# Graph attention layers: the weighted one-hot matrices formed for three chunks at a time

## The chip, the cores and the metric

The kernel runs on one core of one Trainium2 chip, as one program. The time is the device time of one execution in microseconds (us). Five engines of the core take part: TensorE (PE, its weight loads PEld), VectorE (DVE), ScalarE (ACT), GpSimd (POOL) and SyncE (SP).

## What is computed

A network of four graph blocks on 1250 nodes with 128 features and 21250 directed edges. Only the third block matters here: five layers of graph attention with two heads. In one layer, cut to what matters:

```python
edge_emb = edge_attr_full @ ew.T + eb
xw = x @ W
xj = xw[src].reshape(-1, H, D) + edge_emb.reshape(-1, H, D)
xi = xw[dst].reshape(-1, H, D)
alpha = leaky_relu(einsum(xi, att_i) + einsum(xj, att_j), 0.2)
amax = segment_max(alpha, dst)
ea = exp(alpha - amax[dst])
denom = segment_sum(ea, dst)
msg = xj * (ea / (denom[dst] + EPS))[..., None]
out = segment_sum(msg, dst).mean(axis=1) + b
```

The edges are those given and one self loop per node.

## The kernel before

The nodes lie in ten tiles of 128 (T = 10), padded to 1280. An early stage sorts the edges by the tile of their target and cuts them into 186 chunks of 128 edges (CH = 186), each chunk with targets in one tile alone. Partition p of a chunk is one edge. For each edge `g.rec` holds its target's number within the tile (column R_DLO), its 16 attributes and a column of ones; `g.idx` holds the row of its source node.

The third block is `block2` (L1740). It calls `attention` (L1267) once a layer, with `bias` None, so that the flag `raw` (L1281) is always true and the branches under `not raw` never run. Then it runs a finishing part (from L1762 on) that divides by the denominators and applies the layer's weights. A barrier of all engines stands between the two.

One call of `attention` does this, engine by engine:

- **SyncE** stores the node rows `g.h` to the table `node_rows` in device memory, in two DMAs (L1528).
- **GpSimd**, as soon as both are stored, issues 186 indirect DMAs, one per chunk (L1541): each takes a column of 128 row numbers of `g.idx` and brings 128 rows of 128 numbers into a slot of `ring`, which has 84 slots. It waits for the landing of the gather eight before, and from chunk 84 on for the chunk whose slot it takes to be summed. This stream starts at the layer's beginning and goes on beside everything below.
- **TensorE and VectorE** meanwhile look up the logits of all edges (L1340, L1424, L1431), and find each target's largest logit with running maxima along the sorted edges (L1451, L1452, L1460, L1463; `reset` and `carry_on` mark where a target's edges end). VectorE subtracts it (L1477) and **ScalarE** takes the exponential into `g.logits` (L1510), which signals `weights`. ScalarE also copies the attributes of six chunks at a time behind the gathered rows (L1503), so that a slot of `ring` has 145 columns.
- **TensorE** clears its eight banks with products of zeros (L1367).
- **The one-hot stage.** For each chunk and head VectorE forms a 128x128 matrix: `lane` (1 to 128 along the free dimension) compared with the edge's target number, times the edge's weight of that head, in one instruction whose two scalars are columns with one value per partition (L1487). `hot` has eight slots (HOTS = 8), each with both heads; for chunk c VectorE waits until chunk c - 8 is summed, and signals `hots` after the second head. TensorE waits for `hots`, for the gather's landing and for the attributes, and adds two products, one per head, of the one-hot and the slot of `ring` to the target tile's columns of the banks (L1383). In float32 the trace holds each of them as two matmul records, so four a chunk. It signals `summed` after each chunk. Where a chunk's sums go is read from `g.offsets` into registers, twelve chunks at a time.

The order on each engine is written out by hand; nothing is planned at run time. Semaphores that the change touches: `hots`, `summed`, `weights`.

Two earlier stages are used for comparison. In block 0, VectorE forms one-hots of four chunks at a time with instructions of two inputs (L724, L725, L726), in front of the products at L751 and L752, while GpSimd scatters the sorted edges with an indirect DMA per chunk (L685). Line 724 is:

```python
dve.tensor_tensor(hot_s[:, u], lanes, rec2[:, cols, 1].unsqueeze(2).broadcast_to(wide), ALU.is_equal)
```

L1052 is an operation of the same kind over all ten tiles, in a normalisation.

Of the kernel before, what the change touches and what calls it, by code (L numbers as in the profile page):

```python
# [36 lines left out]
LANES = 8  # L37
HOTS = 8
STEP = 145
# [60 lines left out]
def graph_kernel(nc, a, out):  # L100
# [29 lines left out]
    assert T % 2 == 0 and KEYS <= P  # L130
    assert D + NA == STEP and -(-T // PER_BANK) * 512 <= HEAD and SLOTS % RING == 0

# [1133 lines left out]

def attention(g, name, H, F, weights_, bias, logit_terms, last_layer=False):  # L1267

# [11 lines left out]
    HG = H * G  # L1280
    raw = bias is None  # L1281
    SLOTS = g.SLOTS
    bank = [g.ps[:, 512 * k:512 * k + 512] for k in range(8)]
    names = ("folded", "scores", "rows", "rows_copied", "stored", "dve", "split", "looked", "masked", "logits", "edge_rows",
             "scan0", "row0", "carry0", "carry0_turned", "scan1", "row1", "carry1", "carry1_turned", "maxima", "max_turned",
             "shifted", "weights", "hots", "act_side", "summed", "reduced")
    q = {n: g.sem(f"{name}_{n}") for n in names}
# [8 lines left out]
    left = lot.take([P, 3, NB, S])  # L1296
    if raw:
        hot = lot.take([P, HOTS, H, P])
    else:
        hot = lot.take([P, HOTS, 1, P])  # L1300
        msg = lot.take([P, HOTS, HF + H])
    masked = lot.take([P, 2, WIDTH])
# [5 lines left out]
    lg = g.logits  # L1308
    rows = bank[0:4]

# [3 lines left out]
    with nc.Block(name=name) as block:  # L1314
        @block.tensor
        def _(pe):
# [6 lines left out]
            mm.then_inc(q["scores"], 1)  # L1323
            if not raw:
                for t in range(T):
                    if t >= 4:
                        pe.wait_ge(q["rows_copied"], t - 3)
                    pe.matmul(rows[t % 4][:, 0:HF], g.hT[:, t * P:(t + 1) * P], weights_[:, 0:HF],
                              start=True, stop=True).then_inc(q["rows"], 1)

            pe.sem_inc(q["masked"], 2)
# [37 lines left out]
            for r in range(0, CH, 2 * RING):  # L1369
                n = min(2 * RING, CH - r)  # L1370
                _, packed = nc.values_load_multi_w_load_instructions(
                    g.offsets[0:1, r // 2:(r + n) // 2], engines=[mybir.EngineType.PE], min_val=0,
                    max_val=(g.HEAD + 1) * last_at, skip_runtime_bounds_check_because="a sum of at most T - 1 tile widths")
                for c in range(r, r + n):
                    pair = packed[(c - r) // 2]
                    at = nc.s_assert_within((pair >> 11) & (g.HEAD - 1) if c % 2 else pair & (g.HEAD - 1), 0, last_at,
                                            skip_runtime_bounds_check_because="a sum of at most T - 1 tile widths")
                    pe.wait_ge(q["hots"], c + 1)
                    if raw:
                        landed(pe, c)  # L1380
                        pe.wait_ge(q["act_side"], c // RING + 1)
                        for hd in range(H):
                            mm = pe.matmul(g.ps[:, bass.ds(at + hd * g.HEAD, STEP)], hot[:, c % HOTS, hd, :], ring[:, c % SLOTS, :],  # L1383
                                           start=False, stop=True, skip_group_check=True)
                    else:
                        pe.wait_ge(q["act_side"], c + 1)
                        mm = pe.matmul(g.ps[:, bass.ds(at, HF + H)], hot[:, c % HOTS, 0, :], msg[:, c % HOTS, :],
                                       start=False, stop=True, skip_group_check=True)
                    mm.then_inc(q["summed"], 1)

        @block.vector
        def _(dve):
# [4 lines left out]
            found = bank[6][:, 0:NB * S].rearrange("p (b s) -> p b s", b=NB)  # L1397
            if bias is not None:
                last = dve.tensor_tensor(left[:, 0], found, bias[:, HF:HF + S].unsqueeze(1).broadcast_to([P, NB, S]), ALU.add)
            else:  # L1400
                last = dve.tensor_copy(left[:, 0], found)
            c.step(last)
            ends_of = ((slice(0, HALF), 0, slice(0, H)), (slice(HALF, P), 1, slice(H, S)))
# [9 lines left out]
            last.then_inc(q["split"], 1)  # L1413
            if not raw:
                for t in range(T):
                    dve.wait_ge(q["rows"], t + 1)
                    dve.tensor_tensor(g.wide[:, t, 0:HF], rows[t % 4][:, 0:HF], bias[:, 0:HF], ALU.add).then_inc(q["rows_copied"], 1)

            with dve.Fori(0, GROUPS // 2) as i:
# [58 lines left out]
            last.then_inc(q["shifted"], 1)  # L1478

            dve.wait_ge(q["weights"], 1)  # L1480
            for ch in range(CH):
                k = ch % HOTS
                if ch >= HOTS:
                    dve.wait_ge(q["summed"], ch - HOTS + 1)
                if raw:
                    for hd in range(H):
                        last = dve.tensor_scalar(hot[:, k, hd, :], g.lane[:], g.rec[:, ch, R_DLO:R_DLO + 1], lg[:, ch, hd:hd + 1],  # L1487
                                                 ALU.is_equal, ALU.mult)
                    last.then_inc(q["hots"], 1)
                else:  # L1490
                    dve.tensor_scalar(hot[:, k, 0, :], g.lane[:], g.rec[:, ch, R_DLO:R_DLO + 1], None, ALU.is_equal)
                    landed(dve, ch)
                    dve.tensor_tensor(msg[:, k, 0:HF].rearrange("p (h f) -> p h f", h=H),
                                      ring[:, ch % SLOTS, 0:HF].rearrange("p (h f) -> p h f", h=H),
                                      lg[:, ch, 0:H].unsqueeze(2).broadcast_to([P, H, F]), ALU.mult).then_inc(q["hots"], 1)

        @block.scalar
        def _(act):
            def attributes(r):
                if (r + 1) * RING > SLOTS:  # L1500
                    act.wait_ge(q["summed"], (r + 1) * RING - SLOTS)
                at = r * RING % SLOTS
                act.copy(ring[:, at:at + RING, D:STEP], g.rec[:, r * RING:(r + 1) * RING, R_ATTR:R_ATTR + NA]).then_inc(q["act_side"], 1)  # L1503

            act.activation(warm, g.ones[:, 0:1], ACT.Exp)
            if raw:
                for r in range(SLOTS // RING):
                    attributes(r)
            act.wait_ge(q["shifted"], 1)
            act.activation(lg[:, :, 0:H], lg[:, :, 0:H], ACT.Exp).then_inc(q["weights"], 1)  # L1510
            if raw:
                for r in range(SLOTS // RING, CH // RING):
                    attributes(r)
            else:
                act.wait_ge(q["weights"], 1)
                for ch in range(CH):
                    if ch >= HOTS:
                        act.wait_ge(q["summed"], ch - HOTS + 1)
                    act.copy(msg[:, ch % HOTS, HF:HF + H], lg[:, ch, 0:H]).then_inc(q["act_side"], 1)

        @block.sync
        def _(sp):
            held = g.h if raw else g.wide[:, :, 0:HF]
            for n in range(2):
                ts = slice(n * T // 2, (n + 1) * T // 2)
                if not raw:
                    sp.wait_ge(q["rows_copied"], (n + 1) * T // 2)
                sp.dma_start(g.table.rearrange("(t p) d -> p t d", p=P)[:, ts, :], held[:, ts, :]).then_inc(q["stored"], 16)  # L1528
            if last_layer:
                sp.wait_ge(q["shifted"], 1)  # L1530
                sp.dma_start(g.arena[:, 0:2 * T * g.NP].bitcast(F32), g.counts_d).then_inc(g.counts_back, 16)

        @block.gpsimd
        def _(pool):
            pool.wait_ge(q["stored"], 32)
            for ch in range(CH):
                if ch >= LANES:
                    landed(pool, ch - LANES)
                if ch >= SLOTS:
                    pool.wait_ge(q["summed"] if raw else q["hots"], ch - SLOTS + 1)  # L1540
                pool.indirect_dma_start(ring[:, ch % SLOTS, 0:D], None, g.table,  # L1541
                                        bass.IndirectOffsetOnAxis(ap=g.idx[:, 0, ch:ch + 1], axis=0)).then_inc(got[ch % LANES], 16)
# [197 lines left out]
def block2(g):  # L1740
# [10 lines left out]
    for l in range(L):  # L1751
        w_l = g.w2x[:, l, :]
        attention(g, f"b2_{l}", H, F, w_l, None, g.attr_part[:, :, l * H:(l + 1) * H], l == L - 1)
        names = ("dve", "means", "sides", "turned", "rows_copied", "side_copied", "out", "h", "h_turned")
# [289 lines left out]
```

## Time and profile before

| what | value |
|---|---|
| median of 3 runs | 2627.52 us (2625.87 to 2631.73) |
| the profiled execution's own time | 2623.7 us |
| its span, first to last instruction | 2621.9 us |
| busy PE, PEld, DVE, ACT, POOL | 1982.0, 1551.1, 1574.8, 430.5, 1404.2 us |
| mean granted TensorE clock | 0.849 of full |

All rows come from that one profiled execution. Times count from the span's start. Busy shares are averages over stages with different limits, so a stage is read by itself: which engine's work goes on without a gap, what ends the gaps of the others, and what the last instruction of the stage waited for. A releaser behind "<-" is inferred from semaphore events. "issue" is a wait for nothing that the profile shows. The ends of matmuls are modelled.

### The profile page before, as it was taken

The page shows a single profiled execution, that of the slowest core. Times are in us where ns is not written, and L with a number is a line of the kernel's source. Part 1 is how long each engine was busy: PE and PEld are TensorE (multiplying, and loading weights), DVE is VectorE, ACT ScalarE, POOL GpSimd, SP SyncE. Part 2 cuts the span into 40 slices and gives each one's busy share as a digit, 9 for nine tenths or more (in the row PEclk, how much of TensorE's full clock was granted, in tenths as well). Part 3 has the DMA queues.
Part 4 walks back from the last instruction along what each step waited for, and adds up shares of the span by engine and source line. Part 5 has one row for each costly group of instructions (what it writes and reads, how often), then busy time and mean ns, then how long its engine had stood idle before and what let it go on. Part 6 is the DMA issues. An engine that isn't in the chain of part 4 may idle for free. (4 is left out here: it accounts for less than half of the span.)

```text
span 2621.9 us, 43120 instructions
## 1 busy us (share of the span) xinstructions
PE 1982.0 (76%) x12710; PEld 1551.1 (59%) x12710; DVE 1574.8 (60%) x3947; ACT 430.5 (16%) x839; POOL 1404.2 (54%) x1330
## 2 busy tenths in 40 slices
PE   6554599856786777777776777778776777799998
PEld 3332477646785666566655665666555766455665
DVE  8878477458888885448643864396438753311122
ACT  0220132244443300010001000100010000211221
POOL 3777677626661377737773777377737674000000
PEclk9999899975555888778877898789778976899999
DMA  3000000200000121221222121212123212000000
GB/s 115 1 1 2 13 10 10 108 34 1 0 1 0 34 53 53 53 35 53 53 53 35 53 53 53 35 53 53 53 36 109 92 53 34 7 0 0 0 0 10
DMA packets 56269, 92.59 MB, mean 35 GB/s; under 512 B 25789, under 2 KB 40233, under 8 KB 55370
## 3 DMA queue, kind: packets, MB, share of 16 engines
q0 software_dynamic: 40768, 63.28, 10.6%
q1 hardware_dynamic: 15370, 27.55, 3.0%
q8 instruction: 84, 1.38, 0.2%
q14 instruction: 47, 0.39, 0.1%
HBM read 75.38 MB, written 15.29 MB: 35 GB/s over the span
## 5 line engine op out<-in xcount | busy, mean ns | idle before, releaser
L1541 POOL DMA_INDIRECT arena<-node_rows,idx x930 | 886.3, 953 | 520.8 <-DMA node_rows<-h_sb 233.1
L1383 PE MATMUL ps<-arena,scratch 128*128 128x145 f32 x3720 | 700.2, 343 | 208.0 <-issue 93.8
L1383 PEld LDWEIGHTS ps<-arena,scratch 128*128 128x128 f32 x3720 | 592.6, 223 | 317.3 <-issue 310.9
L1487 DVE TENSOR_SCALAR scratch<-lane,rec,logits 128x128 f32<-128x128 f32 x1860 | 531.9, 363 | 328.9 <-PE ps L1383 323.6
L1917 PE MATMUL ps<-arena,h_sb 128*128 128x512 f32 (+1 forms) x720 | 255.9, 513 | 0.1
L685 POOL DMA_INDIRECT sorted_edges<-rec,idx x177 | 181.5, 1025 | 82.5 <-issue 53.4
L499 POOL DMA_INDIRECT paired_edges<-attr_part,idx x167 | 175.8, 1053 | 87.8 <-issue 50.3
L1917 PEld LDWEIGHTS ps<-arena,h_sb 128*128 128x128 f32 x720 | 136.2, 190 | 115.0 <-issue 114.6
L1340 PE MATMUL ps<-scratch,arena 128*128 128x80 bf16 x2880 | 155.0, 213 | 46.1 <-DVE scratch L1424 28.5
L1340 PEld LDWEIGHTS ps<-scratch,arena 128*128 x2880 | 138.7, 105 | 62.1 <-issue 55.7
L2003 DVE TENSOR_TENSOR arena<-ps,arena 128x512 f32<-128x512 f32 (+1 forms) x36 | 21.3, 592 | 227.0 <-PE ps L1917 227.0
L751 PE MATMUL ps<-scratch 128*128 128x128 f32 x536 | 130.3, 325 | 29.8 <-DVE scratch L726 20.6
L751 PEld LDWEIGHTS ps<-scratch 128*128 128x128 f32 x536 | 81.6, 192 | 57.8 <-issue 44.0
L1823 ACT COPY arena<-ps 128x384 f32<-128x384 f32 (+1 forms) x40 | 17.1, 427 | 572.1 <-PE ps L1800 571.9
L1424 DVE TENSOR_TENSOR scratch<-ps,arena 128x480 f32<-128x480 f32 x160 | 99.3, 652 | 12.5 <-PE ps L1340 12.4
L752 PE MATMUL ps<-scratch 128*128 128x128 f32 x536 | 105.7, 280 | 0.0
L1431 DVE TENSOR_REDUCE logits<-scratch 128x480 f32 x160 | 96.2, 643 | 0.0
L1503 ACT COPY arena<-rec 128x102 f32<-128x102 f32 x155 | 37.0, 279 | 356.4 <-PE ps L1383 356.4
L1694 DVE CUSTOM_DVE_ANT_0 h_sb<-arena 128x1280 f32<-128x1280 f32 x40 | 90.4, 2261 | 3.5
L724 DVE TENSOR_TENSOR scratch<-lane,attr_part 128x512 f32<-128x512 f32 x67 | 46.5, 693 | 63.5 <-PE ps L752 41.9
L1667 POOL TENSOR_TENSOR scratch<-scratch,arena 128x1280 f32<-128x1280 f32 x14 | 52.7, 3784 | 58.8 <-ACT scratch L1647 58.8
L752 PEld LDWEIGHTS ps<-scratch 128*128 128x128 f32 x536 | 83.0, 196 | 0.0
(389 smaller groups left out, 2614.3 us busy)
## 6 DMA issues: line engine op xcount, KB each, us to landing
arena<-node_rows,idx POOLq DMA_INDIRECT x930
edge_counts<-arena SPq DMA_DIRECT2D x1, 6400.0 KB, 20.1
arena<-edge_counts SPq DMA_DIRECT2D x1, 6400.0 KB
node_rows<-h_sb SPq DMA_DIRECT2D x10, 320.0 KB, 3.3
sorted_edges<-rec,idx POOLq DMA_INDIRECT x177
paired_edges<-attr_part,idx POOLq DMA_INDIRECT x167
sorted_edges<-rec SPq DMA_DIRECT2D x1, 2112.0 KB, 11.6
rec<-sorted_edges SPq DMA_DIRECT2D x1, 2112.0 KB, 8.0
```

The source lines that it names most:

```text
L499: pool.indirect_dma_start(g.pairs_d, bass.IndirectOffsetOnAxis(ap=pos[0:P, col:col + 1], axis=0), g.pair_in[0:P, col, :], None).then_inc(g ...
L685: pool.indirect_dma_start(g.sorted_d, bass.IndirectOffsetOnAxis(ap=g.idx[:, 0, col:col + 1], axis=0), g.rec[:, col, :], None).then_inc(g.g ...
L751: pe.matmul(g.ps[:, bass.ds(at, P)], hot_d[:, u, k, :], hot_w[:, u, k, :], start=False, stop=True, skip_group_check=True)
L752: pe.matmul(g.ps[:, bass.ds(at + HALF_ROW, P)], hot_s[:, u, k, :], hot_d[:, u, k, :], start=False, stop=True, skip_group_check=True).then_ ...
L1340: mm = pe.matmul(bank[4 + u][:, k * H * 2 * NB:(k + 1) * H * 2 * NB], g.onehotT[:, bass.ds(c * P, P)], scores[:, part].rearrange("p h s b ...
L1383: mm = pe.matmul(g.ps[:, bass.ds(at + hd * g.HEAD, STEP)], hot[:, c % HOTS, hd, :], ring[:, c % SLOTS, :], start=False, stop=True, skip_gr ...
L1424: dve.tensor_tensor(masked[:, u, :].rearrange("p (c h w) -> p c h w", c=CB, h=H), bank[4 + u][:, 0:WIDTH].rearrange("p (c h w) -> p c h w" ...
L1431: dve.tensor_reduce(lg[:, chunks, 0:H], masked[:, u, :].rearrange("p (c h w) -> p c h w", c=CB, h=H), AX_X, ALU.add).then_inc(q["reduced"], 1)
L1487: last = dve.tensor_scalar(hot[:, k, hd, :], g.lane[:], g.rec[:, ch, R_DLO:R_DLO + 1], lg[:, ch, hd:hd + 1], ALU.is_equal, ALU.mult)
L1541: pool.indirect_dma_start(ring[:, ch % SLOTS, 0:D], None, g.table, bass.IndirectOffsetOnAxis(ap=g.idx[:, 0, ch:ch + 1], axis=0)).then_inc( ...
L1694: dve.tensor_tensor_reduce(junk, line[:, h], mask[:, t, :], 1.0, -BIG, ALU.subtract, ALU.max, most[:, h, t:t + 1]).then_inc(q["found"], 1)
L1917: mm = pe.matmul(bank[n][:, 0:e - p], g.h[:, s_, :], C[:, s_, p:e], start=s_ == 0, stop=s_ == T - 1)
```

## The change

Three chunks are taken together (TRIO = 3). One comparison of `lane` with three target columns gives a matrix `equal` of 128 x (3 x 128), which has two buffers; one product of `equal`, read for both heads, with the weights of three chunks and two heads gives 128 x (3 x 2 x 128) in `hot`. HOTS becomes 9. The first comparison stands ahead of the wait for `weights`, and each later one ahead of the product of the trio before it. `hots` counts trios. The branches for a bias, which block 2 doesn't use, are taken out.

```diff
-HOTS = 8
+HOTS = 9
+TRIO = 3
...
-                    pe.wait_ge(q["hots"], c + 1)
-                    if raw:
-                        landed(pe, c)
-                        pe.wait_ge(q["act_side"], c // RING + 1)
+                    pe.wait_ge(q["hots"], c // TRIO + 1)
+                    landed(pe, c)
+                    pe.wait_ge(q["act_side"], c // RING + 1)
...
+            def lanes_equal(r):
+                wide = [P, TRIO, P]
+                dve.tensor_tensor(equal[:, r % 2], g.lane[:].unsqueeze(1).broadcast_to(wide),
+                                  g.rec[:, r * TRIO:(r + 1) * TRIO, R_DLO].unsqueeze(2).broadcast_to(wide),
+                                  ALU.is_equal).then_inc(q["equal"], 1)
+
+            lanes_equal(0)
             dve.wait_ge(q["weights"], 1)
-            for ch in range(CH):
-                k = ch % HOTS
-                if ch >= HOTS:
-                    dve.wait_ge(q["summed"], ch - HOTS + 1)
-                if raw:
-                    for hd in range(H):
-                        last = dve.tensor_scalar(hot[:, k, hd, :], g.lane[:], g.rec[:, ch, R_DLO:R_DLO + 1], lg[:, ch, hd:hd + 1],
-                                                 ALU.is_equal, ALU.mult)
-                    last.then_inc(q["hots"], 1)
...
+            for r in range(CH // TRIO):
+                if r + 1 < CH // TRIO:
+                    if r:
+                        dve.wait_ge(q["hots"], r)
+                    lanes_equal(r + 1)
+                k = r * TRIO % HOTS
+                if (r + 1) * TRIO > HOTS:
+                    dve.wait_ge(q["summed"], (r + 1) * TRIO - HOTS)
+                dve.wait_ge(q["equal"], r + 1)
+                wide = [P, TRIO, H, P]
+                dve.tensor_tensor(hot[:, k:k + TRIO], equal[:, r % 2].unsqueeze(2).broadcast_to(wide),
+                                  lg[:, r * TRIO:(r + 1) * TRIO, 0:H].unsqueeze(3).broadcast_to(wide), ALU.mult).then_inc(q["hots"], 1)
```

## Rows read from the trace of the kernel before

**Rows 1.** The page's costliest groups: gathers, one-hots (count, busy, mean, idle before).

```profile
L1541 POOL DMA_INDIRECT arena<-node_rows,idx x930 | 886.3, 953 | 520.8 <-DMA node_rows<-h_sb 233.1
...
L1487 DVE TENSOR_SCALAR scratch<-lane,rec,logits 128x128 f32<-128x128 f32 x1860 | 531.9, 363 | 328.9 <-PE ps L1383 323.6
```

**Rows 2.** Busy time by stage, L1541 alone, first layer: us, busy (count), clock, DMA.

```profile
886.40:1118.90 232.50, 176.10 (x186) 0.85 0.21 52
```

**Rows 3.** L1541 by itself, first layer: duration ns min/median/max, first and last start.

```profile
L1541 POOL DMA_INDIRECT arena<-node_rows,idx x186: 940/944/1462, 886.4 to 1118.9; - x186
```

**Rows 4.** Timeline at the first layer's end: start us, us, engine, line.

```profile
1118.89 0.95 POOL L1541 DMA_INDIRECT arena<-node_rows,idx  x1 [0.30 <-issue]
...
1124.79 1.33 PE L1383 MATMUL ps<-arena,scratch 128*128 128x145 f32 x4 [0.23 <-issue]
```

**Rows 5.** Timeline from the start of the first layer's one-hots.

```profile
944.05 3.44 PE L1367 MATMUL ps<-zerob 128*128 128x512 bf16 x8 [0.93 <-DVE logits L1477]
...
944.61 15.52 DVE L1487 TENSOR_SCALAR scratch<-lane,rec,logits 128x128 f32<-128x128 f32 x60 [0.62 <-ACT logits L1510]
...
947.32 12.61 PE L1383 MATMUL ps<-arena,scratch 128*128 128x145 f32 x96
```

**Rows 6.** Busy by stage, first layer: PE, PEld, DVE, ACT, POOL, then clock, DMA.

```profile
886.40:944.60 58.20, 36.02 (x608) 30.73 (x607) 49.36 (x95) 0.59 (x2) 44.16 (x47) 0.79 0.19 51
944.60:1000.00 55.40, 49.84 (x360) 45.94 (x357) 49.86 (x190) 3.94 (x14) 42.09 (x44) 0.98 0.21 53
1000.00:1114.00 114.00, 81.50 (x365) 64.79 (x364) 55.69 (x183) 0.84 (x3) 86.17 (x92) 0.82 0.20 53
```

**Rows 7.** Groups of instructions from 944 to 1000 us.

```profile
L1541 POOL DMA_INDIRECT arena<-node_rows,idx x45 | 43.2, 959 | 13.7 <-issue 11.9 <-PE ps L1383 1.8
```

**Rows 8.** Timeline at the first layer's running maxima: two scans, two gathers.

```profile
935.93 1.22 DVE L1451 TENSOR_TENSOR_SCAN h_sb<-reset,ps 96x512 f32<-96x512 bf16 x1
936.45 0.95 POOL L1541 DMA_INDIRECT arena<-node_rows,idx  x1 [0.30 <-issue]
937.18 1.22 DVE L1452 TENSOR_TENSOR_SCAN hT<-reset,h_sb 96x512 f32<-96x512 bf16 x1
937.70 1.46 POOL L1541 DMA_INDIRECT arena<-node_rows,idx  x1 [0.30 <-issue]
```

**Rows 9.** Timelines of DVE and of POOL in block 0: comparisons and scatters.

```profile
333.24 0.69 DVE L725 TENSOR_TENSOR scratch<-lane,attr_part 128x512 f32<-128x512 f32 x1
...
333.29 1.48 POOL L685 DMA_INDIRECT sorted_edges<-rec,idx  x1 [0.30 <-issue]
...
343.87 0.75 DVE L725 TENSOR_TENSOR scratch<-lane,attr_part 128x512 f32<-128x512 f32 x1
...
343.90 0.96 POOL L685 DMA_INDIRECT sorted_edges<-rec,idx  x1 [0.31 <-issue]
```

**Rows 10.** Groups of instructions from 300 to 474 us: the scatters.

```profile
L685 POOL DMA_INDIRECT sorted_edges<-rec,idx x130 | 135.1, 1040 | 39.6 <-issue 39.6
```

**Rows 11.** Single lines: two-input VectorE instructions, ns min/median/max.

```profile
L1435 DVE TENSOR_TENSOR logits<-logits,attr_part x5: 559/559/559, 929.2 to 2006.1; 128x384 f32<-128x384 f32 x5
...
L1052 DVE TENSOR_TENSOR h_sb<-x_sb,stat x4: 1491/1492/1493, 258.4 to 2236.9; 128x1280 f32<-128x1280 f32 x4
```

**Rows 12.** First layer: POOL count of L1541, PE and PEld of L1383; then timelines.

```profile
886.40:1058.92 172.52, 130.75 (x138) 0.87 0.20 53
...
944.00:1061.83 117.83, 90.65 (x549) 79.81 (x549) 0.90 0.20 53
...
1058.91 0.94 POOL L1541 DMA_INDIRECT arena<-node_rows,idx  x1 [0.30 <-PE ps L1383]
...
1061.82 0.76 PE L1383 MATMUL ps<-arena,scratch 128*128 128x145 f32 x4 [0.66 <-DVE scratch L1487]
...
1062.61 0.60 DVE L1487 TENSOR_SCALAR scratch<-lane,rec,logits 128x128 f32<-128x128 f32 x2 [0.82 <-PE ps L1383]
...
1063.72 0.60 DVE L1487 TENSOR_SCALAR scratch<-lane,rec,logits 128x128 f32<-128x128 f32 x2 [0.50 <-PE ps L1383]
```

More of the change, by code:

```diff
@@ L130, in graph_kernel @@
     assert T % 2 == 0 and KEYS <= P
-    assert D + NA == STEP and -(-T // PER_BANK) * 512 <= HEAD and SLOTS % RING == 0
+    assert D + NA == STEP and -(-T // PER_BANK) * 512 <= HEAD and SLOTS % RING == 0 and CH % TRIO == 0 and HOTS % TRIO == 0
     table = nc.dram_tensor("node_rows", [NP, D], F32).ap()
@@ L1264, in message_tiles, with attention @@
         yield slice(full, g.T), last[:, :, :, lo:hi], [1, rest]
-def attention(g, name, H, F, weights_, bias, logit_terms, last_layer=False):
+def attention(g, name, H, F, weights_, logit_terms, last_layer=False):
     nc, T, D, CH, NCH, G, GC = g.nc, g.T, g.D, g.CH, g.NCH, g.G, g.GC
@@ L1280, in attention @@
     HG = H * G
-    raw = bias is None
     SLOTS = g.SLOTS
     bank = [g.ps[:, 512 * k:512 * k + 512] for k in range(8)]
-    names = ("folded", "scores", "rows", "rows_copied", "stored", "dve", "split", "looked", "masked", "logits", "edge_rows",
+    names = ("folded", "scores", "stored", "dve", "split", "looked", "masked", "logits", "edge_rows",
              "scan0", "row0", "carry0", "carry0_turned", "scan1", "row1", "carry1", "carry1_turned", "maxima", "max_turned",
-             "shifted", "weights", "hots", "act_side", "summed", "reduced")
+             "shifted", "weights", "equal", "hots", "act_side", "summed", "reduced")
     q = {n: g.sem(f"{name}_{n}") for n in names}
@@ L1296, in attention @@
     left = lot.take([P, 3, NB, S])
-    if raw:
[L1298 to L1301, printed above, removed]
+    hot = lot.take([P, HOTS, H, P])
+    equal = lot.take([P, 2, TRIO, P])
     masked = lot.take([P, 2, WIDTH])
@@ L1308, in attention @@
     lg = g.logits
-    rows = bank[0:4]
     def landed(eng, c):
@@ L1323, in _ @@
             mm.then_inc(q["scores"], 1)
[L1324 to L1329, printed above, removed]
             pe.sem_inc(q["masked"], 2)
@@ L1377, in _ @@
                                             skip_runtime_bounds_check_because="a sum of at most T - 1 tile widths")
-                    pe.wait_ge(q["hots"], c + 1)
-                    if raw:
-                        landed(pe, c)
-                        pe.wait_ge(q["act_side"], c // RING + 1)
-                        for hd in range(H):
[L1383 to L1387, printed above, removed]
+                    pe.wait_ge(q["hots"], c // TRIO + 1)
+                    landed(pe, c)
+                    pe.wait_ge(q["act_side"], c // RING + 1)
+                    for hd in range(H):
+                        mm = pe.matmul(g.ps[:, bass.ds(at + hd * g.HEAD, STEP)], hot[:, c % HOTS, hd, :], ring[:, c % SLOTS, :],
                                        start=False, stop=True, skip_group_check=True)
@@ L1397, in _ @@
             found = bank[6][:, 0:NB * S].rearrange("p (b s) -> p b s", b=NB)
[L1398 to L1402, printed above, removed]
+            c.step(dve.tensor_copy(left[:, 0], found))
             ends_of = ((slice(0, HALF), 0, slice(0, H)), (slice(HALF, P), 1, slice(H, S)))
@@ L1413, in _ @@
             last.then_inc(q["split"], 1)
[L1414 to L1417, printed above, removed]
             with dve.Fori(0, GROUPS // 2) as i:
@@ L1478, in _ @@
             last.then_inc(q["shifted"], 1)
-            dve.wait_ge(q["weights"], 1)
-            for ch in range(CH):
-                k = ch % HOTS
-                if ch >= HOTS:
-                    dve.wait_ge(q["summed"], ch - HOTS + 1)
-                if raw:
-                    for hd in range(H):
-                        last = dve.tensor_scalar(hot[:, k, hd, :], g.lane[:], g.rec[:, ch, R_DLO:R_DLO + 1], lg[:, ch, hd:hd + 1],
-                                                 ALU.is_equal, ALU.mult)
-                    last.then_inc(q["hots"], 1)
[L1490 to L1495, printed above, removed]
+            def lanes_equal(r):
[4 more added lines that the diff above has]
+            lanes_equal(0)
+            dve.wait_ge(q["weights"], 1)
+            for r in range(CH // TRIO):
[10 more added lines that the diff above has]
+                                  lg[:, r * TRIO:(r + 1) * TRIO, 0:H].unsqueeze(3).broadcast_to(wide), ALU.mult).then_inc(q["hots"], 1)
         @block.scalar
@@ L1505, in _ @@
             act.activation(warm, g.ones[:, 0:1], ACT.Exp)
-            if raw:
-                for r in range(SLOTS // RING):
-                    attributes(r)
+            for r in range(SLOTS // RING):
+                attributes(r)
             act.wait_ge(q["shifted"], 1)
             act.activation(lg[:, :, 0:H], lg[:, :, 0:H], ACT.Exp).then_inc(q["weights"], 1)
[L1511 to L1519, printed above, removed]
+            for r in range(SLOTS // RING, CH // RING):
+                attributes(r)
         @block.sync
         def _(sp):
-            held = g.h if raw else g.wide[:, :, 0:HF]
+            held = g.h
             for n in range(2):
                 ts = slice(n * T // 2, (n + 1) * T // 2)
-                if not raw:
-                    sp.wait_ge(q["rows_copied"], (n + 1) * T // 2)
                 sp.dma_start(g.table.rearrange("(t p) d -> p t d", p=P)[:, ts, :], held[:, ts, :]).then_inc(q["stored"], 16)
@@ L1539, in _ @@
                 if ch >= SLOTS:
-                    pool.wait_ge(q["summed"] if raw else q["hots"], ch - SLOTS + 1)
+                    pool.wait_ge(q["summed"], ch - SLOTS + 1)
                 pool.indirect_dma_start(ring[:, ch % SLOTS, 0:D], None, g.table,
@@ L1752, in block2 @@
         w_l = g.w2x[:, l, :]
-        attention(g, f"b2_{l}", H, F, w_l, None, g.attr_part[:, :, l * H:(l + 1) * H], l == L - 1)
+        attention(g, f"b2_{l}", H, F, w_l, g.attr_part[:, :, l * H:(l + 1) * H], l == L - 1)
         names = ("dve", "means", "sides", "turned", "rows_copied", "side_copied", "out", "h", "h_turned")
```

## The prediction, made blind

> **What bounds the kernel now.** I began with the page's costliest groups, to see what surrounds the changed line. One line of GpSimd gathers has 886 us busy; its only long idle is before the five stages, waiting for the node rows to be stored. The one-hot line has 532 us on VectorE, but 324 us of idle beside it, nearly all waiting for TensorE [rows 1]. So VectorE has slack, and the question is who sets the stage's end. The second view, busy time by stage, counts 186 gathers from the first to the last start of a layer; in the first of the five layers these take 232.5 us, 1.25 us a piece [rows 2]. One gather is 0.944 us in the median [rows 3], and 0.30 us of issue stand before it [rows 8]. Nothing in that chain waits for VectorE: the gathers run through all stages of a layer, first beside the logits, then beside the one-hots. The third view, the timeline at the layer's end, shows that the last gather starts at 1118.89 and the last chunk's matmuls at 1124.79 [rows 4]. A layer's message sum therefore ends when GpSimd's chain ends, plus some 7 us. To read the stage from inside: from 944.6 VectorE issues 60 one-hots in 15.5 us and TensorE does 96 matmul records, 24 chunks, in 12.6 us, 0.525 us a chunk [rows 5]. That eats a backlog of 47 gathers; from about 1000 on TensorE takes each chunk as it lands [rows 6].
>
> **The change, part by part.**
>
> *VectorE's work.* Removed: 372 products of 128x128 a layer, 0.259 us from start to start (15.52 us by 60 [rows 5]), 1.55 us for three chunks. Added: 62 comparisons of 384 elements and 62 products of 768. Two-input float rows give 559 ns at 384 elements and 1492 ns at 1280 [rows 11], 1.04 ns an element between them; so 559 ns and, worked out, 0.96 us: 1.52 us a trio. VectorE saves next to nothing, and it is not on the path. Worth of this part: 0.
>
> *The new waits.* The first comparison moves ahead of the wait for the weights; the first product should end near 946, while TensorE is still zeroing its banks until 947.3 [rows 5]: 0. Each later comparison waits for the product before it, some 0.04 us, and behind it queue only later rounds. A product waits until the trio three back is summed; two trios, at least 3.1 us of matmuls, still lie before TensorE, against 1.5 us for comparison and product. If that cover went, TensorE would wait the difference; while it waits for landings, two trios are 7.5 us. The semaphore, the ninth slot and the removed branch (never taken in block 2) cost 0. No DMA and no gather is moved in its queue.
>
> *What the new instructions do to the gathers.* This carries the forecast. Look at two scans of 1.22 us on VectorE. The one at 935.93 reads one input from PSUM; the gather that starts inside it takes its 0.95 us. The one at 937.18 reads both inputs from SBUF; the gather that starts at 937.70 takes 1.46 us [rows 8]. It was held until the scan ended at 938.40 and needed 0.76 us more; so a gather that isn't held passes that point 0.19 us after its start. Block 0 has the very kind of instruction that the change brings, a comparison of the lane row with a broadcast column, both in SBUF. A scatter that starts 0.05 us after one takes 1.48 us, one that starts 0.03 us after another takes 0.96 us [rows 9]. The rule I read: whoever comes first holds; a VectorE instruction with two SBUF inputs, begun at least some 0.04 us before a gather, delays it by the time to the instruction's end less 0.19 us. In that stage the mean of 130 scatters is 1040 ns [rows 10], 0.08 us over the free one.
>
> The present one-hots read one SBUF tensor and two columns; between 944 and 1000 the 45 gathers beside them average 959 ns [rows 7], 15 over the median [rows 3]. In the whole layer 232.5 us is 1.3 over 185 times 1.25; the held scan of rows 8 is 0.5 of it, so the one-hots' holds are some 0.8 us a layer.
>
> The Trainium skill, "SBUF — State Buffer", section "SBUF: two separate sides", warns in its box that two-port performance modes of VectorE lock GpSimd out of writing descriptors; by that box alone the present one-input instructions would be the ones that block, the new ones would not, and the time would be that of the rival "no hold" below. The same section counts an operation with two SBUF inputs too, against a GpSimd operation that reads SBUF; the scan's 1.46 us agrees with this.
>
> *Dense part.* TensorE's 0.525 us a chunk gives rounds of 1.575 us, of which VectorE holds 1.52. A gather released at a product's end is followed 1.06 us later (0.76 + 0.30) by the next, inside the next product, and waits until that ends: 1.575 - 1.06 - 0.19 = 0.32 us. So one gather per round instead of one per 1.26 us. Some 47 landed chunks are eaten at 1/0.525 - 1/1.575 = 1.27 a us: 37 us, with the start about 25 gathers, 25 x 0.32 = 8.0 us.
>
> *Paced part.* In the first layer 138 gathers have started by 1058.91, and TensorE's record 549, the first of chunk 138, starts at 1061.82, 2.91 us after its gather; VectorE is released at 1062.61, 3.70 us after it; for the next chunk, whose gather started 1.25 us later, it is released at 1063.72, after 3.56 us [rows 12]. A product is released by the third chunk of a trio; the third gather after it starts 3.75 us after that one. The product, released 3.56 to 3.70 us after its gather, has just begun, and ends at about 4.6: delay 4.6 - 3.75 - 0.19 = 0.6 to 0.7 us. When the release is later, the gather slips through, and the comparison behind the product costs the next one 0 to 0.3. At the half clock a chunk's matmuls take 1.33 us instead of 0.76 [rows 4, 12], the release comes after 4.3 us, and both gaps are met: about 0. The granted clock is 0.82 here [rows 6], half speed for about 36% of the time ((1 - 0.82) by 0.5). I take 0.62 us for half of the trios and 0.1 for half: 0.36 a trio. About 112 gathers are left, of which the last nine meet no VectorE work: 34 trios, 12.3 us.
>
> *Sum.* 8.0 + 12.3 = 20.3 us a layer, less 0.8 for the holds that go, is 19.5; five layers are 97.5. The profiled execution took 2623.7 us, 1.8 over its span of 2621.9 and 3.8 under the median of the runs, 2627.5. So 2623.7 + 97.5, rounded to **2720 us**, 3.6% slower.
>
> *Bounds.* The part that no row shows at its own shape is the paced one. Low: every release falls in a gap, 8 - 0.8 = 7.2 us a layer, 36 in all: 2660. High: each trio costs 0.72: 34 x 0.72 + 8 - 0.8 = 31.7 a layer, 158 in all: 2782. I stay near the middle, since releases scatter around the edge at 3.71 us.
>
> **Rivals.**
>
> *No hold, the other side.* The gather reads one index column, and a comparison or product with broadcast inputs might not hold it. Then the present holds vanish and nothing replaces them: 0.8 us a layer, 4 in all: 2620 us, 0.15% faster; with the holds twice as large as I read them, 2616, 0.3% faster. For it: no row shows this gather beside a comparison. Against: the scan and the comparisons of rows 8 and 9, which hold now. It decides if the 137 gathers that start beside one-hots are delayed by under 6 ns each (0.8 us by 137). The forecast needs 0.15 us.
>
> *Only the dense part.* The delays shift the gathers until they fall between products, as the scatters of block 0 partly do (0.08 us on average though VectorE holds most of that stage [rows 10]): 2660 us, slower by 1.4%. For it: a held gather is released exactly when the instruction ends. Against: the release of the next product hangs on a gather itself, so the phase is renewed in each trio.
>
> *Heavier.* Both instructions hold a gather in each trio, 0.77 + 0.37 us less what cannot coincide, say 1.1 x 34 + 8 = 45 us a layer: 2849 us. For it: two gathers start within 1.52 us. Against: a gather released by the product is followed 1.06 us later, when the comparison of 0.56 us is over.
>
> *The change does not do what it says* would be more than 124 one-hot instructions a layer, with VectorE no lighter; it cannot alter the end by itself.
>
> **Chances.** Forecast 0.74 (2680 to 2780), only the dense part 0.12, no hold 0.09, heavier 0.05. A measurement of this kernel can tell about 0.2% from no change. No hold lies near that bound: I give 0.04 to faster, 0.05 to the same. So faster 0.04, same 0.05, slower 0.91. The range for 8 in 10 runs from the low bound to the high one, 2660 to 2780; it leaves out no hold, heavier and part of the dense case's lower side.
>
> **What would show it.** The count of one-hot instructions falls from 1860 to 620, means near 0.56 and 0.96 us. The gathers' mean rises from 953 ns to about 1.06 us, with many between 1.2 and 1.6, each starting inside a product and ending 0.76 us after it; 186 gathers take about 252 us a layer instead of 232. Matmuls still wait for landings in the paced part. Wrong would be a gather mean under 0.97 us, TensorE waiting for products in the paced part, or a last matmul that no longer follows the last gather by about 7 us.

## The result and the profile after

| what | before | after |
|---|---|---|
| median of four runs | 2627.78 us (2625.87 to 2631.73) | 2707.49 us (2704.88 to 2710.73) |
| the profiled execution's own time | 2623.7 us | 2710.73 us |
| mean granted TensorE clock | 0.849 | 0.825 |

The change is slower: the ratio is 1.0309, with a 95% interval of 1.0296 to 1.0322. That is 79.7 us by the medians, and 87.0 us between the two profiled executions (that of before is 4 us under its median, that of after 3 over). The forecast was 2720, with a range of 2660 to 2780.

The page's costliest groups of the kernel after; L1510 are the gathers, L1371 the message products, L1473 the product and L1457 the comparison:

```profile
L1510 POOL DMA_INDIRECT arena<-node_rows,idx x930 | 972.2, 1045 | 518.8 <-issue 245.0
L1371 PE MATMUL ps<-arena,scratch 128*128 128x145 f32 x3720 | 766.0, 362 | 226.9 <-issue 171.4
...
L1473 DVE TENSOR_TENSOR scratch<-scratch,logits 128x768 f32<-128x768 f32 x310 | 297.1, 958 | 460.3 <-PE ps L1371 458.7
...
L1457 DVE TENSOR_TENSOR scratch<-lane,rec 128x384 f32<-128x384 f32 x310 | 172.9, 558 | 11.2 <-ACT logits L1488 0.8
```

VectorE's stage became lighter: 297.1 + 172.9 = 470 us busy instead of 531.9 [rows 1], and its products still wait for TensorE alone. The gathers became longer: 1045 ns in the mean, 953 before. 930 times 92 ns is 86 us, about the whole loss between the two profiled executions.

Busy time by stage, L1510 alone, from the first to the last gather of each of the five layers (us, busy (count), clock, DMA share, GB/s):

```profile
887.70:1138.37 250.67, 194.30 (x185) 0.81 0.19 49
1175.09:1427.17 252.08, 195.70 (x185) 0.78 0.19 48
1464.36:1714.56 250.20, 193.81 (x185) 0.77 0.19 49
1751.23:1999.95 248.72, 192.34 (x186) 0.77 0.19 49
2035.73:2287.24 251.51, 191.30 (x186) 0.80 0.25 75
sum 1253.18, POOL 967.44; mean POOL 193.49
```

The first layer took 232.5 us before [rows 2]; the same view of before, cut at the same places, gives 232.5, 233.0, 232.5, 232.8 and 238.6 for the five, 1169.4 in all. So the chain of gathers grew by 1253.2 - 1169.4 = 83.8 us, nearly all of the 87.0 between these two executions. The other 3 us were not followed.

That this chain still sets the layer's end, the timeline at the first layer's end shows: the last gather starts at 1138.37, and the last matmuls end at 1145.58, 7.2 us later, as before [rows 4].

```profile
1138.37 0.95 POOL L1510 DMA_INDIRECT arena<-node_rows,idx  x1 [0.30 <-issue]
...
1142.85 2.73 PE L1371 MATMUL ps<-arena,scratch 128*128 128x145 f32 x8 [0.33 <-issue]
```

The prediction cuts the one-hot stage into a dense part, in which TensorE eats the backlog of landed chunks, and a paced part, in which it takes each chunk as it lands. The gathers' groups in the first layer's dense part (944.7 to 990 us) and in its paced part (990 to 1138.4):

```profile
L1510 POOL DMA_INDIRECT arena<-node_rows,idx x31 | 36.3, 1172 | 9.4 <-issue 9.4
...
L1510 POOL DMA_INDIRECT arena<-node_rows,idx x111 | 116.8, 1052 | 33.8 <-issue 26.5 <-PE ps L1371 7.3
```

Over the free 944 ns [rows 3] this is 31 x 0.228 = 7.1 us and 111 x 0.108 = 12.0 us, 19.1 in the layer, where the prediction had 8.0 and 12.3. What a gather takes over the free 944 ns is called its hold from here on. The timeline at the beginning of the dense part:

```profile
946.61 0.95 DVE L1473 TENSOR_TENSOR scratch<-scratch,logits 128x768 f32<-128x768 f32 x1
...
947.23 1.14 POOL L1510 DMA_INDIRECT arena<-node_rows,idx  x1 [0.30 <-issue]
...
948.75 6.10 PE L1371 MATMUL ps<-arena,scratch 128*128 128x145 f32 x48
949.05 0.56 DVE L1457 TENSOR_TENSOR scratch<-lane,rec 128x384 f32<-128x384 f32 x1
949.53 0.95 DVE L1473 TENSOR_TENSOR scratch<-scratch,logits 128x768 f32<-128x768 f32 x1
950.14 1.16 POOL L1510 DMA_INDIRECT arena<-node_rows,idx  x1 [0.30 <-issue]
950.51 0.56 DVE L1457 TENSOR_TENSOR scratch<-lane,rec 128x384 f32<-128x384 f32 x1
950.99 0.95 DVE L1473 TENSOR_TENSOR scratch<-scratch,logits 128x768 f32<-128x768 f32 x1
951.60 1.15 POOL L1510 DMA_INDIRECT arena<-node_rows,idx  x1 [0.30 <-issue]
```

There is one gather in each round of 1.46 us (949.53 to 950.99). It starts 0.61 us into the product, and ends 0.81 us after the product's end (950.48 to 951.30). The next starts 0.30 us later, inside the next product. Only the first six rounds are like this. From 957 us on VectorE has to wait for TensorE now and then, and the rounds take 1.49 to 3.11 us. In the paced part, three timelines in which a product begins shortly before a gather:

```profile
1102.26 0.96 DVE L1473 TENSOR_TENSOR scratch<-scratch,logits 128x768 f32<-128x768 f32 x1 [1.71 <-PE ps L1371]
1102.33 1.71 POOL L1510 DMA_INDIRECT arena<-node_rows,idx  x1 [0.30 <-PE ps L1371]
...
1600.96 1.03 DVE L1473 TENSOR_TENSOR scratch<-scratch,logits 128x768 f32<-128x768 f32 x1 [1.73 <-PE ps L1371]
1601.01 0.94 POOL L1510 DMA_INDIRECT arena<-node_rows,idx  x1 [0.30 <-issue]
...
2170.43 1.02 DVE L1473 TENSOR_TENSOR scratch<-scratch,logits 128x768 f32<-128x768 f32 x1 [1.81 <-PE ps L1371]
2170.46 0.94 POOL L1510 DMA_INDIRECT arena<-node_rows,idx  x1 [0.30 <-PE ps L1371]
```

By the trace's records in ns, the product of the first pair leads its gather by 61 ns, and the gather takes 0.77 us more; those of the other two lead by 44 and 33 ns and hold nothing. In the whole trace the three products with leads of 24, 33 and 44 ns hold nothing, and each of the 15 with leads of 52 to 107 ns holds 0.72 to 0.78 us. In the three that hold nothing it is the product that is a little longer: 1.02 to 1.03 us for 0.958.

### The profile page after: what moved, and what is told of

It is laid out like the page before. It is cut to its first block and busy times, and to the rows that moved or that the text cites. A ratio compares the mean times of both kernels' runs of the same rounds, so it can differ in the third digit from the quotient of the medians.

```text
span 2708.9 us, 42168 instructions
## 1 busy us (share of the span) xinstructions
PE 2048.5 (76%) x12703; PEld 1595.8 (59%) x12710; DVE 1506.9 (56%) x2707; ACT 430.7 (16%) x839; POOL 1496.8 (55%) x1330
## 5 line engine op out<-in xcount | busy, mean ns | idle before, releaser
L1510 POOL DMA_INDIRECT arena<-node_rows,idx x930 | 972.2, 1045 | 518.8 <-issue 245.0
L1371 PE MATMUL ps<-arena,scratch 128*128 128x145 f32 x3720 | 766.0, 362 | 226.9 <-issue 171.4
L1371 PEld LDWEIGHTS ps<-arena,scratch 128*128 128x128 f32 x3720 | 636.3, 236 | 358.2 <-issue 350.7
L1473 DVE TENSOR_TENSOR scratch<-scratch,logits 128x768 f32<-128x768 f32 x310 | 297.1, 958 | 460.3 <-PE ps L1371 458.7
L686 POOL DMA_INDIRECT sorted_edges<-rec,idx x177 | 188.3, 1064 | 79.2 <-issue 52.4
L1457 DVE TENSOR_TENSOR scratch<-lane,rec 128x384 f32<-128x384 f32 x310 | 172.9, 558 | 11.2 <-ACT logits L1488 0.8
L1399 DVE TENSOR_TENSOR scratch<-ps,arena 128x480 f32<-128x480 f32 x160 | 99.3, 651 | 12.4 <-PE ps L1329 12.3
```

The costliest lines, as they stand in the source:

```text
L686: pool.indirect_dma_start(g.sorted_d, bass.IndirectOffsetOnAxis(ap=g.idx[:, 0, col:col + 1], axis=0), g.rec[:, col, :], None).then_inc(g.g ...
L1399: dve.tensor_tensor(masked[:, u, :].rearrange("p (c h w) -> p c h w", c=CB, h=H), bank[4 + u][:, 0:WIDTH].rearrange("p (c h w) -> p c h w" ...
L1457: dve.tensor_tensor(equal[:, r % 2], g.lane[:].unsqueeze(1).broadcast_to(wide), g.rec[:, r * TRIO:(r + 1) * TRIO, R_DLO].unsqueeze(2).broa ...
L1473: dve.tensor_tensor(hot[:, k:k + TRIO], equal[:, r % 2].unsqueeze(2).broadcast_to(wide), lg[:, r * TRIO:(r + 1) * TRIO, 0:H].unsqueeze(3). ...
```

## Experiments

The theory (T) is that VectorE instructions with two inputs in SBUF hold the gathers. Two rivals could lose the 80 us too: the signals for three chunks at a time (W), and the mere length of a VectorE instruction between two signals (L). In the code shown, "..." stands for what is left out. All kernels ran beside the kernel before, whose median was 2628.0 us for the first four and 2627.17 for the last three.

**1. The trio's order and signals, with the old instructions.**

```diff
-                    lanes_equal(r + 1)
...
-                dve.wait_ge(q["equal"], r + 1)
...
-                dve.tensor_tensor(hot[:, k:k + TRIO], equal..., lg..., ALU.mult)...
+                for ch in range(r * TRIO, (r + 1) * TRIO):
+                    for hd in range(H):
+                        last = dve.tensor_scalar(hot[:, ch % HOTS, hd, :], g.lane[:], g.rec[...], lg[...],
+                                                 ALU.is_equal, ALU.mult)
+                last.then_inc(q["hots"], 1)
```

> The kernel after the change with its trio order, its nine slots and one signal per trio, but the one-hots formed by the old instruction, six per trio. Theory T (a VectorE instruction with two SBUF inputs holds a gather that starts inside it): nothing holds for long, 2622 to 2634 us, gather mean 950 to 956 ns. Rival W (the coarser signals make TensorE wait for VectorE): the time stays near that of the change, 2695 to 2715 us, with the gathers' mean near 953 ns.

Measured 2629.36 us, ratio 1.0012 (0.9996 to 1.0028); the gathers' mean is 956 ns. Nine slots, later signals and the wait for a whole trio cost nothing that can be told from noise. W falls, and the loss lies in the two new instructions.

**2 and 3. The same kernel with one more VectorE instruction per trio, whose result nobody reads:** with two inputs in SBUF, or with one.

```diff
+                flat = g.rec[:].rearrange("p c k -> p (c k)")[:, 0:768].rearrange("p (a b) -> p a b", a=6)
+                dve.wait_ge(q["junk"], r)
+                dve.tensor_tensor(junk, flat, g.lane[:].unsqueeze(1).broadcast_to([P, 6, P]), ALU.mult).then_inc(q["junk"], 1)
```

In the third kernel the last line is:

```diff
+                dve.tensor_reduce(junk[:, :, 0:1], flat, AX_X, ALU.add).then_inc(q["junk"], 1)
```

> The kernel of e1 with one more VectorE instruction per trio, of 768 elements and with two SBUF inputs, its result unused, put right behind the wait for the summed trio. T: its 0.96 us holds gathers as the product does, less often, since the six one-hots behind it hold nothing: about 6 us a layer, 2645 to 2685 us, gather mean 975 to 1020 ns. Rival L (any long instruction on VectorE does it, by its length or by making the one-hots late): e2 and e3 differ by under 6 us. W: as e1.

> The kernel of e2 with a reduction of the same 768 elements, one SBUF input, in place of the two-input instruction; about as long on VectorE. T: it holds nothing, 2622 to 2636 us, gather mean 950 to 958 ns. L: the same time as e2, whichever that is.

Measured 2756.9 us with two inputs (ratio 1.0492, 1.0475 to 1.051) and 2631.15 with one (1.0004, 0.9992 to 1.0015). Groups of instructions of the kernel with two, then of the one with one:

```profile
L1503 POOL DMA_INDIRECT arena<-node_rows,idx x930 | 1022.8, 1100 | 518.9 <-issue 237.1 <-DMA node_rows<-h_sb 233.6 <-PE ps L1371 44.2
...
L1462 DVE TENSOR_TENSOR scratch<-rec,lane 128x768 f32<-128x768 f32 x310 | 294.8, 951 | 237.1 <-PE ps L1371 233.9 <-ACT logits L1481 3.1
```

```profile
L1503 POOL DMA_INDIRECT arena<-node_rows,idx x930 | 883.2, 950 | 529.4 <-DMA node_rows<-h_sb 242.2 <-issue 208.8 <-PE ps L1371 72.2
L1371 PE MATMUL ps<-arena,scratch 128*128 128x145 f32 x3720 | 664.0, 328 | 243.3 <-DVE scratch L1465 142.4 <-issue 78.2 <-DMA arena<-node_rows,idx 17.6
...
L1462 DVE TENSOR_REDUCE scratch<-rec 128x6 f32<-128x768 f32 x310 | 292.3, 943 | 89.4 <-PE ps L1371 86.0 <-ACT logits L1481 3.1
```

The two added instructions stand at the same place and are equally long, 951 and 943 ns. With one input TensorE even waits 142 us for VectorE, and the time stays, since the gathers keep their 950 ns. With two inputs they take 1100. L falls. The two differ in more than their inputs, though: one multiplies and writes 768 elements, the other adds up and writes 6. The scans of the kernel before don't differ so. Each of L1451 and L1452 [rows 8] writes 512 elements in 1.22 us. In the five layers ten gathers begin inside those of L1451, with one input in SBUF, and are held by 17 ns at most; of the ten inside those of L1452, with two, the five that begin with 0.70 to 0.71 us to go are held by 0.50 to 0.52 us. So it is the inputs. The size with two inputs was expected at 2645 to 2685 and missed by over 70 us; the last section returns to it.

**4. One chunk at a time, with the new kind of instruction.**

```diff
-TRIO = 3
+TRIO = 1
```

> The kernel after the change with one chunk at a time in place of three: a comparison of 128 and a product of 256 elements, each with two SBUF inputs. T: each hold ends sooner (about 0.29 and 0.43 us less 0.19), so though three times as many instructions hold, the cost falls to some 7 to 8 us a layer: 2645 to 2680 us, gather mean 980 to 1010 ns. If the cost went with the count of two-input instructions or with all the elements they read, it would be no lower than that of the change, 2705 us or more.

Measured 2658.2 us, ratio 1.0123 (1.0106 to 1.014). Groups of instructions:

```profile
L1510 POOL DMA_INDIRECT arena<-node_rows,idx x930 | 916.1, 985 | 521.4 <-DMA node_rows<-h_sb 233.9 <-issue 226.4 <-PE ps L1371 54.5
...
L1473 DVE TENSOR_TENSOR scratch<-scratch,logits 128x256 f32<-128x256 f32 x930 | 393.4, 423 | 227.9 <-PE ps L1371 224.8 <-DVE scratch L1457 0.2
...
L1457 DVE TENSOR_TENSOR scratch<-lane,rec 128x128 f32<-128x128 f32 x930 | 271.9, 292 | 33.6 <-ACT logits L1488 2.1
```

There are three times as many instructions and 195 us more of busy VectorE (665 for 470), and the loss is 30 us, not 80. What counts is how long one instruction holds, not how many there are or how busy VectorE is.

**5. The products moved to ScalarE,** six instructions a trio with one column as scale; VectorE keeps the comparisons.

```diff
-                dve.tensor_tensor(hot[:, k:k + TRIO], equal..., lg..., ALU.mult)...
...
+                        last = act.activation(hot[:, ch % HOTS, hd, :], equal[:, r % 2, j, :], ACT.Identity, scale=lg[:, ch, hd:hd + 1])
```

> The kernel after the change with the products moved to ScalarE, two instructions a chunk, and only the comparisons of 384 elements left on VectorE. T: only 0.56 us can hold, about 3.5 us a layer: 2630 to 2655 us, gather mean 958 to 985 ns. Rival W or L: the trio signals are the same and the products are later, so the time is no lower than that of the change, 2705 us or more.

Measured 2643.39 us, ratio 1.0068 (1.0051 to 1.0085); the gathers' mean is 970 ns. Without the long product four fifths of the loss are gone; what is left, 16 us, goes with the comparisons of 0.56 us, VectorE's only two-input instructions in these loops.

**6. The product moved in time:** a one-input instruction of 0.5 us ahead of it, behind its waits.

```diff
                 dve.wait_ge(q["equal"], r + 1)
+                dve.wait_ge(q["junk"], r)
+                dve.tensor_reduce(junk, g.rec[:].rearrange("p c k -> p (c k)")[:, 0:336].rearrange("p (a b) -> p a b", a=3), AX_X, ALU.add).then_inc(q["junk"], 1)
                 wide = [P, TRIO, H, P]
```

> The kernel after the change with a reduction of 336 elements (one SBUF input, some 0.5 us, result unused) put in front of each product, behind its waits. T with the phase that the prediction reads: in the paced part the product now starts after the third gather has started, and ends about when the next one needs its index, so the extra work makes the kernel faster by 15 to 40 us: 2665 to 2695 us. If the holds came at random phases: about the time of the change, 2695 to 2720 us. If VectorE's own time counted: slower than the change, up to 62 x 0.5 x 5 = 155 us more.

Measured 2753.5 us, ratio 1.0485 (1.0468 to 1.0503). 2665 to 2695 was expected: a miss, and on the wrong side of the change's own 2707.5. Its gathers in the dense part (944.7 to 990 us) and in the paced part of the first layer (990 to 1138.4), and the timeline of the dense part:

```profile
L1513 POOL DMA_INDIRECT arena<-node_rows,idx x25 | 38.5, 1540 | 7.6 <-issue 7.6
...
L1513 POOL DMA_INDIRECT arena<-node_rows,idx x109 | 116.6, 1070 | 33.2 <-issue 24.4 <-PE ps L1372 8.8
...
957.18 0.95 DVE L1476 TENSOR_TENSOR scratch<-scratch,logits 128x768 f32<-128x768 f32 x1
957.38 1.57 POOL L1513 DMA_INDIRECT arena<-node_rows,idx  x1 [0.30 <-issue]
...
959.05 0.95 DVE L1476 TENSOR_TENSOR scratch<-scratch,logits 128x768 f32<-128x768 f32 x1
959.25 1.56 POOL L1513 DMA_INDIRECT arena<-node_rows,idx  x1 [0.30 <-issue]
```

In the dense part the spacer makes a steady round of 1.87 us. A held gather is followed 0.81 + 0.30 = 1.11 us after the product's end; now the next product has only just begun, and the hold grows to 0.62 us. 25 x 0.60 = 14.9 us a layer instead of 7.1. In the paced part, where the shift should have brought the product into a gap, nothing is gained: 109 x 0.126 = 13.7 us for 12.0. The next section says why.

**7. The comparison with one input** (three instructions with a column as scalar), the product as in the change.

```diff
-                dve.tensor_tensor(equal[:, r % 2], g.lane..., g.rec..., ALU.is_equal)...
+                for j in range(TRIO):
+                    ch = r * TRIO + j
+                    last = dve.tensor_scalar(equal[:, r % 2, j, :], g.lane[:], g.rec[:, ch, R_DLO:R_DLO + 1], None, ALU.is_equal)
```

> The kernel after the change with the comparisons formed by three one-input instructions of 128 elements, so that only the product of 768 has two SBUF inputs. T: the product does most of the holding, about 15 us a layer: 2680 to 2710 us, gather mean 1020 to 1045 ns. If the comparisons did most of it: under 2660 us.

Measured 2713.75 us, ratio 1.0335 (1.0317 to 1.0352), 4 us over the upper end expected; the gathers' mean is 1041 ns, for 1045. The product alone makes the whole loss. Experiments 5 and 7 don't add up to the change (16 and 87 us, for 80). In the timeline of the dense part the comparison at 950.51 runs beside the gather that the product has just let go, and is over before the next one starts, so there it can't hold anything; that this is the whole of the difference was not counted.

No version beats the kernel before. Where the holds are gone (1 and 3) the gathers take their 950 to 956 ns, as before, and so does the chain that sets the end.

## Why the prediction held, and where it did not

- **What bounds the layer** was read rightly: the end still follows the last gather by 7 to 8 us, and the 83.8 us by which the gathers' chain grew are nearly the whole loss between the two executions.
- **VectorE's work and the new waits, 0 each,** were right: experiment 1 has the trio's order, slots and signals without the new instructions and is even, experiment 3 adds 292 us of VectorE work to it and is even too, and the new instructions take 0.558 and 0.958 us (0.56 and 0.96 predicted), 620 of them.
- **Who comes first holds** was right in this kernel, with an edge between 0.044 and 0.052 us by the records' starts; the last section has an exception from experiment 2. The size of a hold was a little off: a held gather needs 0.81 us after these instructions, not the 0.76 read behind the scan, so that the point of no return lies 0.13 us after a gather's start, not 0.19. The Trainium skill, "SBUF — State Buffer", section "SBUF: two separate sides", has whichever starts first keep the shared port for its whole instruction, and lists a VectorE operation with two SBUF inputs among the holders against a GpSimd operation that reads SBUF. Experiments 2 and 3 agree, at 2756.9 us for two inputs and 2631.15 for one. That the one who comes second waits for the whole instruction is borne out for the gathers alone: many products start while a gather runs, and none of the 310 takes over 1.033 us, for 0.958 in the median. The measurement decides here.
- **The dense part** was mis-sized in both factors: 25 gathers at 0.32 us, 8.0 us, against 31 at 0.228, 7.1 us. The round of 1.575 us came from TensorE's 0.525 us a chunk in the kernel before [rows 5], and that pace was near that of the old one-hots, 2 x 0.259 us. Now TensorE does 48 records, twelve chunks, in 6.10 us, 0.508 a chunk, and VectorE, three trios ahead at first, goes round in 1.46 us. The prediction's own formula is the round less the time to the next gather less the point. With the measured parts it gives 1.46 - 1.11 - 0.13 = 0.22 us for the first six rounds, whose gathers are held by 0.20 to 0.22, and 1.87 - 1.24 = 0.63 for experiment 6, where they are held by 0.62. Behind the first six, the holds go from 0 to 0.61 us with the length of the round. That their mean is again near 0.22 is luck, and so is it that the errors in number and size nearly cancel.
- **The paced part** came out in size (12.0 us for 12.3). The prediction had two cases, a product at full clock that just catches the third gather for 0.62 us, and one at half clock, or released late, that costs 0.1. Both are there, with other sizes. From 45 us after the first product on, the five layers' traces hold 178 products that start while gathers run: 52 hold nothing, 40 up to 0.2 us, 35 from 0.2 to 0.5, and 51 over 0.5; the mean is 0.28, and 0.03 more comes from the comparisons, 0.31 together, where the prediction took 0.36. The granted clock has two levels here, full (2.4 GHz) and half (1.2 GHz), and in the first layer's paced part it changes between them every 3 to 10 us, 0.76 in the mean. At full clock 94 products start, 2.75 us in the median after the end of the third gather of the trio whose sum releases them, and hold 0.42 us in the mean, 46 of them over 0.5. At half clock 84 start, 3.31 us after that end, and hold 0.12, five of them over 0.5. First a view of L1473 around one of each, from 1044.2 and from 1051 us (us, busy (count), clock, DMA share, GB/s), then the two products and their gathers:

```profile
1044.20:1050.80 6.60, 1.91 (x2) 1.00 0.18 50
1051.00:1057.60 6.60, 0.96 (x1) 0.50 0.19 50
...
1045.20 0.96 DVE L1473 TENSOR_TENSOR scratch<-scratch,logits 128x768 f32<-128x768 f32 x1 [1.53 <-PE ps L1371]
1045.44 1.53 POOL L1510 DMA_INDIRECT arena<-node_rows,idx  x1 [0.30 <-issue]
...
1054.63 0.96 DVE L1473 TENSOR_TENSOR scratch<-scratch,logits 128x768 f32<-128x768 f32 x1 [3.55 <-PE ps L1371]
1055.36 1.05 POOL L1510 DMA_INDIRECT arena<-node_rows,idx  x1 [0.30 <-issue]
```

The trace of experiment 7 repeats this: 0.40 us at full clock, 0.12 at half. Experiment 6 starts each product some 0.44 us later, and the two cases change places: 0.25 us at full clock (84 products), 0.31 at half (101). Its expectation looked at the first case alone; the mean over both stays 0.28, since the loss at half clock makes up for the gain at full. Why 21 of the 94 products at full clock still hold nothing was not followed.
- **The sum** was 97.5 us, against 83.8; the layers grew by 18.2, 19.1, 17.7, 15.9 and 12.9, where each was to grow by 19.5. The fifth layer's chain was already 6 us longer before, at 238.6 us, while 79 GB/s moved instead of 52 or 53. The holds in it grew by 14.9 us, so some 2 us of them did not lengthen the chain; the rest of the shortfall is that gathers were held less, which was not followed.
- **The rivals.** *No hold* falls by the gathers' mean of 1045 ns and by experiments 2 and 3. *Only the dense part* falls: the paced part is 12.0 of 19.1 us. *Heavier* would want 45 us a layer, and none grew by over 19.1. That the change does not do what it says falls with the count of 620.

## What to carry to other kernels

Before VectorE's instructions are joined into longer ones with two SBUF inputs, look at what GpSimd issues beside them. If a chain of indirect DMAs sets the end, such an instruction can hold it for most of its own length (here up to 0.78 of 0.958 us, in experiment 2 longer still), and VectorE's saved time is worth nothing. Instructions with one input and a column as scalar left the chain free (experiment 1); shorter instructions with two inputs cost 30 us (4), and the products on ScalarE left 16 (5). Where the start of one instruction hangs on an engine whose clock changes, work out its phase at each level and weigh the two by the share of each: a shift that helps at one level can hurt at the other. Where one stream's release starts the next collision, write down the round.

## What was not expected of the hardware

The hold can reach a gather that started first, when the two-input instruction follows directly on a one-input instruction with column scalars. Timeline of experiment 2 in the dense part:

```profile
962.38 0.59 DVE L1465 TENSOR_SCALAR scratch<-lane,rec,logits 128x128 f32<-128x128 f32 x2
...
962.80 1.85 POOL L1503 DMA_INDIRECT arena<-node_rows,idx  x1 [0.31 <-issue]
962.89 0.94 DVE L1462 TENSOR_TENSOR scratch<-rec,lane 128x768 f32<-128x768 f32 x1
```

This gather began 0.09 us before the added instruction, and took 0.90 us more than a free one. In the five layers 69 gathers began 0.04 to 0.20 us before an added instruction that followed so, and each was held by 0.87 to 1.40 us, some 66 us in all; of ten that began as early before one with VectorE idle ahead of it, none was held. Experiment 2 lies 72 us over its upper end, so this is of the size of what its expectation lacked; that it is all of it is not shown.

It is not enough that some instruction runs directly ahead. In experiment 6 each product follows directly on the one-input reduction, and of the 22 gathers that began 0.04 to 0.20 us before such a product none was held. One of them:

```profile
1028.09 0.50 DVE L1474 TENSOR_REDUCE scratch<-rec 128x3 f32<-128x336 f32 x1 [0.80 <-PE ps L1372]
1028.40 0.94 POOL L1513 DMA_INDIRECT arena<-node_rows,idx  x1 [0.30 <-PE ps L1372]
1028.51 0.95 DVE L1476 TENSOR_TENSOR scratch<-scratch,logits 128x768 f32<-128x768 f32 x1
```

Why the one-hots with column scalars matter stays open; by themselves, beside an instruction of one input, they leave the gathers at 950 ns, 6 over a free one (experiment 3).
